# Third query projection placed inside the second cross-attention head, with two context halves split on GpSimd

**Trace summary.** One profiled execution on the slowest core, in us unless ns is written; L12 is line 12 of the kernel. 1 busy time (PEld: TensorE's weight loads), 2 busy tenths in 40 slices (PEclk: granted clock), 3 DMA queues, 4 the chain that ended last, 5 costly groups with the idle time before them and its releaser, 6 DMA issues.

```text
span 239.4 us, 4488 instructions; the slowest of 8 cores (238.2 to 239.4 us)
## 1 busy us (share of the span) xinstructions
PE 226.4 (95%) x1569; PEld 170.7 (71%) x1569; DVE 138.5 (58%) x382; ACT 129.1 (54%) x318; POOL 87.1 (36%) x114
## 2 busy tenths in 40 slices
PE   7999969999989999999999999999999999999990
PEld 7998837777666656475867766888886596976860
DVE  2789898797974467456655452333434475644312
ACT  2689947888864315465665653134543383645120
POOL 6006357232022244494073140333335259370000
PEclk9999999999999999999999999999999999999997
DMA  6999928502500024088896599500001677200000
GB/s 145 306 246 333 283 108 189 164 1 47 132 3 0 1 57 122 0 197 253 222 226 157 168 238 312 164 0 0 0 3 24 105 193 254 87 0 4 0 3 22
DMA packets 17762, 28.55 MB, mean 119 GB/s; under 512 B 3646, under 2 KB 4300, under 8 KB 17740
## 3 DMA queue, kind: packets, MB, share of 16 engines
q1 hardware_dynamic: 17660, 28.19, 43.1%
q10 hardware_dynamic: 80, 0.07, 0.1%
HBM read 28.12 MB, written 0.13 MB: 118 GB/s over the span
## 4 chain that ended last, share of the span: by engine, by line
PE 63%; issue 4%; DVE 2%; ACT 1%; POOLq 0%; POOL 0%
PE bank L253 10%; PE bank L255 9%; PE bank L254 9%; PE bank L1256 8%; PE bank L1233 6%; PE bank L1300 5%; PE bank L1264 4%; PE bank L1202 3%; PE bank L1192 2%; PE bank L1239 1%; DVE qT_lo L972 1%; PE bank L1296 1%; PE bank L1170 1%; ACT qT_hi L749 1%; PE bank L1270 1%
## 5 line engine op out<-in xcount | busy, mean ns | idle before, releaser
L692 ACT ACTIVATE s_self<-s_self,nm_self 128x128 f32<-128x128 f32 x64 | 28.3, 443 | 10.7 <-DVE nm_self L893 10.4
L602 POOL TENSOR_TENSOR k_inv<-k_ms,minus_half 128x4 f32<-128x4 f32 x12 | 12.1, 1011 | 46.6 <-DVE k_ms L929 46.4
L979 DVE TENSOR_REDUCE x_nm<-bank 128x1 f32<-128x768 f32 x16 | 15.3, 954 | 11.8 <-PE bank L1256 11.6
L999 DVE TENSOR_TENSOR pT_lo<-bank,pT_hi 128x512 fp32r<-128x512 f32 x24 | 15.8, 684 | 9.2 <-ACT pT_hi L767 8.6
L893 DVE CUSTOM_DVE_ANT_0 s_self<-bank,distance 128x128 f32<-128x128 f32 x64 | 18.9, 349 | 0.4 <-PE bank L1121 0.2
L938 DVE SCALAR_TENSOR_TENSOR k_lo<-bank,norm_weights,k_hi 128x512 fp32r<-128x512 f32 x12 | 9.0, 749 | 17.4 <-ACT k_hi L729 17.4
L767 ACT ACTIVATE pT_hi<-bank 128x512 fp32r<-128x512 f32 x24 | 13.6, 597 | 9.8 <-PE bank L1264 9.4
L758 ACT ACTIVATE prob<-bank,x_nm 128x768 f32<-128x768 f32 x16 | 14.4, 902 | 6.0 <-DVE x_nm L979 5.9
L1170 PE MATMUL bank<-ident,s_self 128*128 128x128 f32 x96 | 16.0, 277 | 1.8 <-DVE attended L919 1.1
L729 ACT ACTIVATE k_hi<-bank,norm_weights 128x512 fp32r<-128x512 f32 x12 | 8.2, 687 | 16.7 <-PE bank L1192 16.6
L1170 PEld LDWEIGHTS bank<-ident,s_self 128*128 128x128 f32 x96 | 11.5, 140 | 7.4 <-DVE attended L919 1.7
(11 more groups left out here) (241 smaller groups left out, 621.7 us busy)
## 6 DMA issues: line engine op xcount, KB each, us to landing
staged<-in_Wq SPq DMA_DIRECT2D x8, 1024.0 KB, 9.7
staged<-in_Wo SPq DMA_DIRECT2D x8, 1024.0 KB, 8.3
staged<-in_w_attn SPq DMA_DIRECT2D x12, 256.0 KB, 6.7
staged<-in_Wk SPq DMA_DIRECT2D x2, 1024.0 KB, 10.8
staged<-in_ctxT SPq DMA_DIRECT2D x4, 256.0 KB, 9.7
staged<-in_Wv SPq DMA_DIRECT2D x4, 256.0 KB, 10.4
staged<-in_w_proj SPq DMA_DIRECT2D x1, 1024.0 KB, 14.4
staged<-in_Wv SPq DMA_DIRECT2D x1, 1024.0 KB, 6.7
```

The source lines that it names most:

```text
L692: nc.scalar.activation(s_sb[:, i, b:e], s_sb[:, i, b:e], ACT.Exp, bias=nm[:, c % 2, i, qt:qt + 1], scale=-1.0, accum_out=rsum[:, c % 4, i, ...
L999: nc.vector.tensor_tensor(pT_lo[:, 2 * p:2 * p + 2, :], bank[:, ring_bank(what, a), :].rearrange("p (a r) -> p a r", a=2), f32(pT_hi[:, 2 ...
```

**Old kernel.**

| | us |
|---|---|
| median of 3 runs | 241.42 (241.03 to 242.71) |
| the profiled execution | 241.18 |
| its span, slowest core | 239.4 |
| TensorE (PE) busy | 226.4 (95%) |
| VectorE (DVE) busy | 138.5 (58%) |
| ScalarE (ACT) busy | 129.1 (54%) |
| GpSimd (POOL) busy | 87.1 (36%) |

**Task.**

```python
    kv = jnp.concatenate([context, latents], axis=1)
    ...
    q = (latents @ Wq).reshape(bsz, q_len, HEADS, HEAD_DIM).transpose(0, 2, 1, 3)
    k = (kv @ Wk).reshape(bsz, kv_len, KV_HEADS, HEAD_DIM).transpose(0, 2, 1, 3)
    v = (kv @ Wv).reshape(bsz, kv_len, KV_HEADS, HEAD_DIM).transpose(0, 2, 1, 3)
    q = rms_norm(q, q_norm_w)
    k = rms_norm(k, k_norm_w)
    ...
    scores = jnp.einsum('bhgqd,bhkd->bhgqk', qg, k) * scale
    probs = jax.nn.softmax(scores.astype(jnp.float32), axis=-1).astype(q.dtype)
    out = jnp.einsum('bhgqk,bhkd->bhgqd', probs, v)
    ...
    return out @ Wo
```

**Change tried.**

- `START_BUSY` has 10 instead of 13 products of the identity before the first projection.
- The low halves of context pieces 2 and 3 are made by GpSimd, right after the high halves; those of 0 and 1 stay on VectorE and now stand together before `VB`. The weight splits 2 and 3 of the first value weights stand earlier. The counts that others wait for follow.
- In the last self-attention groups `PC` stands before the exponentials of group 7, and one part more of the projections lies inside the loop, one less behind it.
- `QP` 2 moves from the start of head 2 into head 1, behind the output product `W` 0 and ahead of `QT` 1; its readout `QR` 2 stands behind `QT` 1, and `QS` 2 behind `XR` (2, 0).

```diff
@@ -46,7 +46,7 @@
 
 FH, FD, FM = 16, 32, 128
 
-START_BUSY = (7, 13)
+START_BUSY = (7, 10)
 BUSY = (2, 1, 1, 6, 1, 2)
 WIDE = D // 2
 HPT = P // FD
@@ -71,6 +71,7 @@
 SPLITS = [l for l, (what, _) in enumerate(LOADS) if what in ("wv", "wq", "wk", "ctx", "K", "V")]
 CONTEXT = LOADS.index(("ctx", 0))
 WEIGHTS = [l for l in SPLITS if l != CONTEXT]
+CONTEXT_ON_POOL = (2, 3)
 ON_VECTOR = 4
 RING = (4, 7)
 
@@ -79,8 +80,10 @@
 
     order = [("VP", 0)] + [("S", 0)] + [("VP", i) for i in range(1, KT)]
     order += [("CH", i) for i in range(KT)]
+    order += [("CL", i) for i in (2, 3)]
     order += [("E", 0), ("E", 1), ("WS", (FIRST_WEIGHTS, 0)), ("E", 2), ("WS", (FIRST_WEIGHTS, 1)), ("E", 3),
-              ("CL", 0), ("VB", 0), ("S", QUAD), ("T", 0), ("T", 1), ("CL", 1)]
+              ("CL", 0), ("CL", 1), ("WS", (FIRST_WEIGHTS, 2)), ("VB", 0), ("S", QUAD), ("T", 0), ("T", 1),
+              ("WS", (FIRST_WEIGHTS, 3))]
 
     def units(chosen, *between):
 
@@ -119,21 +122,16 @@
         j, early, pair = c * QUAD, c < 4, c >= 2 and c % 2 == 0
         if early:
             a_part()
-        if c == 1:
-            order.append(("WS", (FIRST_WEIGHTS, 2)))
+        if c == NQ - 1:
+            order.append(("PC", c // 2 - 1))
         order.append(("E", j))
-        if c == 1:
-            order.extend([("CL", 2), ("WS", (FIRST_WEIGHTS, 3))])
-        if c >= 3 and c % 2:
+        if c >= 3 and c % 2 and c < NQ - 1:
             order.append(("PC", c // 2 - 1))
         order.append(("E", j + 1))
         if c >= 3 and c % 2:
             order.append(("PA", c // 2 - 1))
         turned(j - 2)
-        if c == 1:
-            order.append(("CL", 3))
-        if early or c < 6:
-            a_part()
+        a_part()
         turned(j - 1)
         if pair:
             order.append(("R", c // 2 - 1))
@@ -143,7 +141,8 @@
         if c == 1:
             order.append(("XB", 0))
         turned(j)
-        a_part()
+        if c < NQ - 1:
+            a_part()
         turned(j + 1)
         if c + 1 < NQ:
             order.append(("S", j + QUAD))
@@ -171,18 +170,20 @@
         order.extend((what, (first, t)) for what in ("XE", "XR") for t in range(XT))
         for h in range(first, last + 1):
             more = h < last
-            products = [("QP", h // 2 + 1), ("QR", h // 2 + 1)] if h % 2 == 0 and h + 2 < KVH else [None] * 2
-            summed = [("QS", h // 2 + 1)] if h % 2 == 0 and h + 2 < KVH else []
+            projects = h in (0, GH)
+            products = [("QP", h // 2 + 1), ("QR", h // 2 + 1)] if projects else [None] * 2
+            summed = [("QS", h // 2 + 1)] if projects else []
             turned = ("QT", h // 2 + 1) if h == 2 else None
             output = ("W", h - 1) if h > first else None
             if h == first + 1:
-                steps = [("TT", (h, 0)), ("TT", (h, 1)), output, ("QT", h // 2 + 1), ("TT", (h, 2)), ("OO", (h, 0)), ("XS", (h + 1, 0)),
-                         ("RT", h), ("XE", (h + 1, 0)), ("XS", (h + 1, 1)), ("OO", (h, 1)), ("XR", (h + 1, 0))]
+                steps = [("TT", (h, 0)), ("TT", (h, 1)), output, ("QP", 2) if h == 1 else None, ("QT", h // 2 + 1), ("QR", 2) if h == 1 else None, ("TT", (h, 2)),
+                         ("OO", (h, 0)), ("XS", (h + 1, 0)), ("RT", h), ("XE", (h + 1, 0)),
+                         ("XS", (h + 1, 1)), ("OO", (h, 1)), ("XR", (h + 1, 0)), ("QS", 2) if h == 1 else None]
                 steps += [("WS", (SECOND_VALUES, i)) for i in {1: (2, 3)}.get(h, ())]
                 steps += [("XE", (h + 1, 1)), ("OO", (h, 2)), ("XR", (h + 1, 1)), ("OT", h)]
                 if GH <= h < GH + KT - 1:
                     steps.append(("PB", h - GH + 1))
-                order.extend(steps)
+                order.extend(e for e in steps if e is not None)
                 continue
             steps = [products[0]]
             steps += [("XS", (h + 1, 0))] * more + [products[1], ("TT", (h, 0)), ("TT", (h, 1))]
@@ -405,15 +406,25 @@
             else:
                 eng.wait_ge(slot_in[slot], 16 * (turn - (slot < IN_PIECES - SLOTS)))
 
+        def context_in(eng, i):
+
+            if i in CONTEXT_ON_POOL:
+                eng.wait_ge(lo_pool, CONTEXT_ON_POOL.index(i) + 1)
+            else:
+                eng.wait_ge(lo_vector, KT * (ON_VECTOR - 1) + i + 1)
+
         def consumed(eng, l):
 
             what, h = LOADS[l]
             if l in SPLITS:
                 n = SPLITS.index(l)
-                if n < ON_VECTOR:
+                if l == CONTEXT:
+                    context_in(eng, 1)
+                    context_in(eng, KT - 1)
+                elif n < ON_VECTOR:
                     eng.wait_ge(lo_vector, KT * (n + 1))
                 else:
-                    eng.wait_ge(lo_pool, KT * (n + 1 - ON_VECTOR))
+                    eng.wait_ge(lo_pool, len(CONTEXT_ON_POOL) + KT * (n + 1 - ON_VECTOR))
             elif what == "proj":
                 eng.wait_ge(y_ps, TT)
             elif what == "Q":
@@ -617,6 +628,10 @@
                                             .to_broadcast([P, GRP, HD]), ALU.mult).then_inc(q_nrm_made, 1)
                 elif what == "WS":
                     split_lo(*a)
+                elif what == "CL" and a in CONTEXT_ON_POOL:
+                    pool.wait_ge(c_his, a + 1)
+                    nc.gpsimd.tensor_tensor(cT_lo[:, a, :], staged[:, CONTEXT % SLOTS, a, :], f32(cT_hi[:, a, :]), ALU.subtract)\
+                        .then_inc(lo_pool, 1)
                 elif what == "PB":
 
                     if a == 0:
@@ -893,7 +908,7 @@
                         nc.vector.tensor_tensor_reduce(out=s_sb[:, i, b:e], in0=bank[:, i, b:e], in1=rel[:, rel0:S],
                                                        scale=SLOPES[h], scalar=3e38, op0=ALU.add, op1=ALU.min,
                                                        accum_out=nm[:, c % 2, i, qt:qt + 1]).then_inc(s_out if qt else s_half, 1)
-                elif what == "CL":
+                elif what == "CL" and a not in CONTEXT_ON_POOL:
                     split_lo(CONTEXT, a)
                 elif what == "VB":
                     values_biased()
@@ -1144,10 +1159,10 @@
                     if n >= CT:
                         ring_emptied(pe, "XT", n - CT)
                 load = SPLITS.index(LOADS.index((kind, group)))
-                pe.wait_ge(lo_pool, KT * (load - ON_VECTOR) + i + 1)
+                pe.wait_ge(lo_pool, len(CONTEXT_ON_POOL) + KT * (load - ON_VECTOR) + i + 1)
 
                 if u == 0:
-                    pe.wait_ge(lo_vector, KT * (ON_VECTOR - 1) + i + 1)
+                    context_in(pe, i)
                 rows = (cT_hi[:, i, tokens(n)], cT_lo[:, i, tokens(n)]) if n < CT else \
                     (xT_hi[:, i, tokens(n - CT)], xT_lo[:, i, tokens(n - CT)])
                 last = three_passes(nc, bank[:, unit_bank(u), :], *rows, kv_w[kind][0][:, i, :], kv_w[kind][1][:, i, :],
```

**Predicted.** The prediction took TensorE, busy 95% of the span, to bound the kernel. About 3.6 us gained and about 3.8 us lost cancel to +0.2 us: 241.6 us, range 238.8 to 243.8.

**Effect.** New time over old: 1.0194, so slower.

| | before | after |
|---|---|---|
| median of 6 runs, us | 241.28 | 246.02 |
| range, us | 241.03 to 242.71 | 245.05 to 247.82 |
| ratio, 95% interval | | 1.0194 (1.0151 to 1.0236) |
| the profiled execution, us | 241.18 | 245.76 |
| its span, slowest core, us | 239.4 | 243.9 |

The changed kernel is 4.7 us slower. The prediction was 241.6 us with a range up to 243.8.

What follows compares the result with a forecast made beforehand.

Steps and rivals of the forecast that it cites:

- The load wait: Cross-attention head 1, before the moved third query projection: TensorE stands about 3.0 us until the later weight load lands.
- The bank: Head 1, after the moved projection: the next transposition of probabilities waits for ScalarE to empty its bank, another 1.2 us.
- The clock: Gap before the moved projection: a clock fall was named only as a way to slower, with no size of its own.
- worst case: Head 1: loads land later than before or the clock falls in the gap; the stall grows to 6 us, 244.5 us.
- The lost filler: Cross-attention head 2, which loses the third query projection as filler: said to add next to nothing.
- The gain of the first phase: Self-attention phase and start: closed waits and three fewer warming products return together about 3.6 us.
- The sum: Whole kernel: gain about 3.6 us and loss about 3.8 us cancel, +0.2 us.
- issuing the copy of the attended inverse earlier: Self-attention: with projection parts moved beside it, returns about 0.9 of the 1.1 us wait on VectorE's product.
- the waits for low halves: Self-attention: waits of 1.5 us (context, VectorE) and 1.2 us (value weights, GpSimd) close; most of 2.7 us back.

**Why the prediction was wrong.**

**Main cause.** The third query projection was moved to a place where its weights have not landed. With that move undone and all else of the change kept, the kernel took 239.01 us instead of 246.02; with that move alone, 248.96 instead of 241.10. With weights that had landed it took 240.77 us, so 5.25 of the 7.0 us are the late load and what it brings. On the slowest core TensorE stood 3.3 us, and the projection behind it then took 1.7 us more because it ran in large part at half clock, which ten idle products put into the gap prevented.

**The load wait: right.** The prediction took the later of the two loads to land 11.6 us after its issue, as in the trace of before, counted 3.0 us of standing, and argued that an earlier start moves issue and use alike. The slowest core stood 3.3 us, its load landed after 11.7 us.

**The bank: right.** It said that the next transposition waits until ScalarE has copied the turned queries and then the projection, 1.2 us. The trace shows 1.18 us on the slowest core and 1.2 on all eight.

**The clock: the first step that failed.** The prediction put a fall of the clock in the gap only into its sentence on the worst case, not into the sum. In the trace after, TensorE stood 2.9 to 3.3 us on four cores. On all four the granted clock was at 0.5 within 1.3 us of the start of the projection, which took 5.31 us instead of 3.65 on the slowest. On the other four, which stood 0.5 to 1.7 us for the load, the clock stayed at 1.0 there. With the projection moved alone, six cores stood 2.2 to 3.4 us and the clock fell on all six. Ten idle products in the gap kept the clock up, brought the projection back to 3.65 us and the kernel to 243.57. A gap of 3 us on TensorE was forecast, and its price was the gap plus 1.7 us. The Trainium skill, "TensorE: Matmul & The Clock Gate", section "What's actually happening", describes half rate as the state after idleness and activity as what lifts it; the trace agrees, with 0.5 after the gap and 1.0 again from about 128 us.

**The lost filler: the second.** The prediction said that head 2, which loses the projection as filler, adds next to nothing. It adds 0.4 us before the transposition of the probabilities, which waits for ScalarE's exponential, and 0.7 us before the transposition of the inverse sums, put down to VectorE's low halves: 1.1 us. Before, the 3.65 us of the projection lay over both. With the projection back in head 2 both waits are gone, and TensorE waits there only for the low half of the turned queries, 0.3 us in two places, as in the kernel before.

**The gain of the first phase: the third.** The sum had 3.6 us; measured with the projection put back it is 241.10 - 239.01 = 2.1 us. Two terms were wrong. The 0.9 us that issuing the copy of the attended inverse earlier should return never came: the wait for VectorE's product went from 1.1 to 1.3 us. Before, VectorE was done with the score reductions of two heads and waited for that copy; after, the copy ended at 65.57 us, but the reductions of the two heads ran on VectorE from 65.85 us, ahead of the product. The product before and after, slowest cores:

```profile
68.47 0.42 DVE L919 TENSOR_TENSOR attended<-bank,attended 128x256 f32<-128x256 f32 x1 [1.59 <-ACT attended L697]
```

```profile
65.19 0.38 ACT L712 ACTIVATE attended<-bank 128x256 f32<-128x256 f32 x1 [0.22 <-PE bank L1200]
65.85 0.29 DVE L908 CUSTOM_DVE_ANT_0 s_self<-bank,distance 128x128 f32<-128x128 f32 x1
...
66.96 0.42 DVE L934 TENSOR_TENSOR attended<-bank,attended 128x256 f32<-128x256 f32 x1
```

The other term is the waits for low halves: the two context halves given to GpSimd collide with VectorE on some cores. Where the collision struck, TensorE waited 0.74 us for the values' bias and up to 0.7 us for the scores' bias. The two cores below show it, first the slowest and then the fastest of the changed kernel (start, length, engine, line):

```profile
23.84 2.75 POOL L633 TENSOR_TENSOR cT_lo<-staged,cT_hi 128x512 fp32r<-128x512 f32 x2 [0.80 <-ACT cT_hi L671]
...
23.89 1.53 DVE L867 SCALAR_TENSOR_TENSOR kT_odd_lo<-pT_self,odd,kT_odd_hi 128x256 fp32r<-128x256 f32 x1
...
25.34 0.28 DVE L908 CUSTOM_DVE_ANT_0 s_self<-bank,distance 128x128 f32<-128x128 f32 x1
```

```profile
23.22 0.47 DVE L867 SCALAR_TENSOR_TENSOR kT_odd_lo<-pT_self,odd,kT_odd_hi 128x256 fp32r<-128x256 f32 x1
...
23.58 2.57 POOL L633 TENSOR_TENSOR cT_lo<-staged,cT_hi 128x512 fp32r<-128x512 f32 x2 [1.22 <-ACT cT_hi L671]
...
23.61 0.28 DVE L908 CUSTOM_DVE_ANT_0 s_self<-bank,distance 128x128 f32<-128x128 f32 x1
```

The same VectorE instruction takes 0.47 us if it starts before GpSimd's subtraction and 1.53 us if it starts 0.05 us after it. The five cores of the changed kernel with the long one (1.53 or 1.54 us) are the five that span 242.5 us or more; the three with the short one (0.47 or 0.48) span 237.9 to 239.1. The late ones reach the first query projection at 94.9 to 97.0 us, the others at 93.5 to 94.5. (The 97.0 us is core 6, whose granted clock was 0.72 on average between 30 and 36 us, behind waits of 0.4 to 1.3 us; no other core of that execution has this.)

The price of the collision can be read from the cores of the changed kernel and of the three kernels derived from it, 32 in all. The 14 with the short instruction reach the first query projection at 93.3 to 94.5 us, 93.7 on average; the 18 with the long one at 94.4 to 97.0 us, 95.1 on average; the eight of the kernel before at 96.4 to 97.7 us, 97.2 on average. So the first phase gained about 3.5 us where the collision was missed (there the two waits that the change set out from, 1.5 and 1.2 us, are gone but for 0.4 us on one core) and about 2.1 us where it struck, and the slowest core of each of the four kernels is one of the latter. No kernel was run with the context halves alone, so this price of about 1.4 us is read from rows and not from a run.

The cores with the long instruction also waited longest for the weights of the third projection in this execution, 1.7 to 3.3 us against 0.5 to 0.8. The collision is not needed for that: with the projection moved alone nothing of the context is on GpSimd, and six of eight cores waited 2.2 to 3.4 us. What sets the landing time of a load on a core stays open.

**The sum.** The gain was 2.1 us instead of 3.6. The loss was 7.0 us instead of 3.8: by the rows 3.3 for the load, 1.7 clock, 1.2 bank and 1.1 filler, less 0.3 for one wait for a low half that vanished. Both errors point the same way. The difference, 4.9 us, is the changed kernel against the kernel before in the later series (241.10 us); against the first measurement of the kernel before (241.28 us) it is 4.7.

**What to carry to other kernels.**

Before a product is moved ahead, set the landing of its operands against the new start on the slowest core, not on the median one: here the later load landed 8.9 to 11.7 us after its issue, and only the late ones made the time. A gap of 2 to 3 us on a TensorE that has been busy is to be priced with the slower products behind it (1.7 us here on most of the cores concerned, 2.9 us on the slowest core of the kernel with the projection moved alone). Against the changed kernel, filling the gap with idle products won 2.45 us although they compute nothing, and leaving the projection where its weights had landed won 7.0. A large product that sits in front of an exponential or a readout may be hiding it, so what it hides belongs into the sum of moving it away. Work moved to a less busy engine can slow the one it was taken from: by the rows the context halves on GpSimd cost about 1.4 us on the cores where they started first.

**What the runs showed of the hardware that was not expected.**

VectorE and GpSimd stand in each other's way by order of start and not by share. In the traces of the changed kernel and of the three runs derived from it, 32 cores in all, VectorE's subtraction with two operands in SBUF took 1.53 to 1.59 us on the 18 cores where GpSimd's subtraction had started at the same moment or up to 0.06 us earlier, and 0.47 or 0.48 us on the 14 where VectorE's instruction started first, by 0.06 to 0.52 us. The kernel before shows the same at another place, rows of its slowest core:

```profile
29.08 2.67 POOL L558 TENSOR_TENSOR wv_lo<-staged,wv_hi 128x512 fp32r<-128x512 f32 x2
...
30.73 1.58 DVE L825 TENSOR_TENSOR cT_lo<-staged,cT_hi 128x512 fp32r<-128x512 f32 x1
...
32.78 0.68 DVE L825 TENSOR_TENSOR cT_lo<-staged,cT_hi 128x512 fp32r<-128x512 f32 x1
```

The low half of the context that started while GpSimd split value weights took 1.58 us, the other three 0.67 to 0.69. The long one ended the wait of 1.5 us that the change set out from; 0.9 us of that wait is this lengthening. The Trainium skill, "SBUF — State Buffer", section "SBUF: two separate sides", says that the port pair of the two engines is held by whichever starts first for its whole instruction, and that a VectorE operation with two SBUF inputs counts against a GpSimd operation that reads SBUF; these rows agree.

Cores that run the same program also drifted apart, and the time is that of the slowest: their spans differ by 1.2 us before and by 6.0 us after. In the trace after, the same VectorE instruction started up to 0.06 us behind GpSimd's on some cores and ahead of it on others, and the same load landed after 8.9 us on one core and after 11.7 us on another.
